# Layer 0 attention as one pipeline over four batches, with the projections in pieces between its steps

**Profile.** One profiled execution on the slowest core, in us unless ns is written; L12 is line 12 of the kernel. 1 busy time (PEld: TensorE's weight loads), 2 busy tenths in 40 slices (PEclk: granted clock), 3 DMA queues, 4 the chain that ended last, 5 costly groups with the idle time before them and its releaser, 6 DMA issues. The chain is left out here.

```text
span 1894.9 us, 34550 instructions
## 1 busy us (share of the span) xinstructions
PE 1520.6 (80%) x12068; PEld 1147.8 (61%) x12080; DVE 1095.2 (58%) x2959; ACT 787.2 (42%) x1997; POOL 458.3 (24%) x453
## 2 busy tenths in 40 slices
PE   4999899899899676898494787299645677989996
PEld 2577567567567476576392555199634534579964
DVE  2576566476466553567544766745355713458956
ACT  1454445345345233456122544055322322269911
POOL 3000000000000044321144000155464203434364
PEclk8999999899999878899696999589867889999998
DMA  8000000000000212001223200122210400012211
GB/s 219 2 1 1 9 1 2 1 10 2 1 9 2 65 47 50 18 18 36 74 60 114 74 17 13 42 61 71 54 32 23 136 9 1 1 32 64 61 52 52
DMA packets 84763, 72.81 MB, mean 38 GB/s; under 512 B 13815, under 2 KB 72488, under 8 KB 84086
## 3 DMA queue, kind: packets, MB, share of 16 engines
q1 hardware_dynamic: 74677, 50.27, 9.4%
q0 software_dynamic: 9920, 20.34, 4.6%
HBM read 52.26 MB, written 18.31 MB: 37 GB/s over the span
## 5 line engine op out<-in xcount | busy, mean ns | idle before, releaser
L433 PE MATMUL accs<-shared 128*64 128x128 f32 (+5 forms) x5066 | 422.0, 271 | 62.3 <-DVE shared L1985 47.2
L433 PE MATMUL wide<-shared 128*128 128x128 f32 (+2 forms) x3104 | 415.9, 359 | 32.7 <-ACT shared L1334 24.1
L433 PEld LDWEIGHTS accs<-shared 128*64 128x64 f32 (+3 forms) x5066 | 375.1, 156 | 91.2 <-issue 61.2
L433 PEld LDWEIGHTS wide<-shared 128*128 128x128 f32 (+2 forms) x3104 | 284.5, 182 | 109.0 <-issue 41.0
L1334 ACT ACTIVATE shared<-wide,nm 128x746 f32<-128x746 f32 x240 | 209.8, 879 | 289.1 <-DVE nm L1841 224.2
L1214 POOL TENSOR_TENSOR rstd<-ve,nhalf 128x6 f32<-128x6 f32 x35 | 47.0, 1344 | 906.9 <-DVE ve L1714 894.8
L1841 DVE TENSOR_REDUCE nm<-wide 128x1 f32<-128x746 f32 x192 | 170.4, 928 | 143.0 <-PE wide L433 142.8
L1190 POOL DMA_INDIRECT shared<-xs,idx x172 | 176.8, 1028 | 274.5 <-PE turn L676 140.1
L1334 ACT ACTIVATE shared<-wide,shared 128x128 f32<-128x128 f32 x564 | 158.4, 377 | 103.5 <-PE wide L433 70.9
L555 PE MATMUL turn<-ident,shared 128*128 128x128 f32 x1152 | 169.5, 284 | 13.7 <-DVE shared L1820 12.4
L555 PEld LDWEIGHTS turn<-ident,shared 128*128 128x128 f32 x1152 | 125.8, 143 | 74.5 <-issue 50.3
(11 more groups left out here) (305 smaller groups left out, 2015.4 us busy)
## 6 DMA issues: line engine op xcount, KB each, us to landing
ys<-shared SPq DMA_DIRECT2D x172, 64.0 KB, 1.6
shared<-in_L2w SPq DMA_DIRECT2D x32, 256.0 KB, 5.7
xs<-xn SPq DMA_DIRECT2D x14, 384.0 KB, 3.1
shared<-in_L3w SPq DMA_DIRECT2D x20, 256.0 KB, 5.4
shared<-in_L0w SPq DMA_DIRECT2D x16, 256.0 KB, 4.5
shared<-in_L1w SPq DMA_DIRECT2D x16, 256.0 KB, 4.6
shared<-xs,idx POOLq DMA_INDIRECT x172
w_sh<-in_sh SPq DMA_DIRECT2D x1, 2304.0 KB
```

The source lines that it names most:

```text
L433: return pe.matmul(o, l, r, start=start, stop=stop)
```

**Timings so far.**

| what | value |
|---|---|
| time, median of 3 runs | 1895.87 us (1895.8 to 1899.26) |
| profiled execution, its own time and span | 1896.65 us, 1894.9 us |
| busy TensorE, VectorE, ScalarE, GpSimd over the span | 80%, 58%, 42%, 24% |
| first projection of layer 0 starts, last output projection ends | 42.79 us, 642.15 us |
| TensorE busy from 105 to 180 us, inside the first batch | 73.23 of 75 us, granted clock 1.00 |
| TensorE busy from 60 to 75 us, the start of the first batch | 10.26 of 15 us, granted clock 0.77 |
| TensorE busy from 195 to 210 us, the first boundary | 12.58 of 15 us, granted clock 1.00 |
| TensorE busy from 210 to 225 us | 11.99 of 15 us, granted clock 0.89 |

**Reference program.**

```python
def attention0(x, w_q, w_k, w_v, w_out, b_out):      # x: layer norm of h, [4, 746, 128]
    q, k, v = x @ w_q, x @ w_k, x @ w_v              # each [4, 746, 8 * 64]
    s = einsum('qhd,khd->qhk', q / sqrt(64), k)      # in each batch, for each head
    e = exp(s - max(s, axis=-1))
    o = einsum('khf,qhk->qhf', v, e) / e.sum(axis=-1)
    return o.reshape(4, 746, 512) @ w_out + b_out    # added to h
```

**Patch.** The units of all batches form one list of 96, ordered by batch, then by pair of heads, then by tile. The projections of the next pair are cut into six pieces (two halves each of q, k and v), one behind each step, through the buffer `turn[1]`, and ScalarE empties all of them; only the six of the very first pair come ahead. The tiles qT, kT and v0 hold two pairs instead of four. A group of four units is now four tiles of one or two pairs, so the output projection waits until all pairs of a tile are done, and is made for two tiles at a time, at three places per batch, the first one inside the batch and the others 3 and 4 steps into the next. The `SIDE` steps shift with it. The new lines of the diff (`-` lines of the long hunks, which stand in the code above, are left out):

```diff
-SIDE = {"A0": ((3, 4, 5, 6, 7), (10, 11, 12))}
+SIDE = {"A0": ((6, 7, 8, 9, 10), (12, 13, 14))}
 PAIRS = H0 // 2
+UNITS = NT * PAIRS
+N0 = B * UNITS
...
-        qT, kT = part(4 * TP, 4, TP), part(4 * TP, 4, TP)
-        v0 = part(NT * 512, NT, 512)
+        qT, kT = part(2 * TP, 2, TP), part(2 * TP, 2, TP)
+        v0 = part(2 * TP).rearrange("p (u j c) -> p u j c", u=2, j=NT)
...
+        oT0 = part(PAIRS * TP, PAIRS, TP)
+        rs0, rT0 = part(512), part(512)
...
-            rs0, rT0, oT0 = part(512), part(512), part(512, NF, P)
...
+        def out_group(b, i):
+            return b * UNITS // 4 + (4 if i == 0 else 5)
+        def out_jobs(s):
+            return [(b, i) for b in range(B) for i in range(3) if s == b * UNITS + (23, 27, 28)[i]]
...
 # TensorE
+            def project0(n, i, ring):
+                b, hp = divmod(n, PAIRS)
+                if i == 0 and hp == 0:
+                    turned("A0", b)
+                opened(ring)
+                half, cols = i % 2, slice(hp * P, (hp + 1) * P)
+                if i < 4:
+                    ins = mm(ring.t[:, 0:HALF], W["wq" if i < 2 else "wk"][:, cols], xs(b, half * HALF, HALF))
+                else:
+                    for j in range(3):
+                        ins = mm(ring.t[:, j * P:(j + 1) * P], xs(b, (3 * half + j) * P, P), W["wv"][:, cols])
+                filled(ring, ins, ("P0", n, i))
...
+            def turn_probs(u, q):
+                ring = turn[q % 2]
...
+            def values(u):
+                n, t = divmod(u, NT)
+                if t == 0:
+                    moved("P0", n, 4)
+                    moved("P0", n, 5)
...
+                g, c = divmod(u, 4)
+                if c == 0:
+                    opened(accs[g % 2])
...
+            def out_proj(b, i):
+                g = out_group(b, i)
+                moved("O0", g)
+                opened(accs[g % 2])
+                for t in (2 * i, 2 * i + 1):
+                    for c in range(PAIRS):
+                        ins = mm(accs[g % 2].t[:, (t % 2) * P:(t % 2 + 1) * P], oT0[:, c, t * P:(t + 1) * P],
+                                 W["wo"][:, c, :], c == 0, c == PAIRS - 1)
+                filled(accs[g % 2], ins, ("Y0", b, i))
...
+            norm_turn("A0", 0)
+            for i in range(NT):
+                project0(0, i, turn[i % 2])
+            for s in range(N0 + 5):
+                if s < N0:
+                    scores(s)
+                for b, i in out_jobs(s):
+                    out_proj(b, i)
+                if 1 <= s < N0 + 1:
+                    turn_probs(s - 1, 0)
+                    turn_probs(s - 1, 1)
+                if s >= 5 and (s - 5) % 4 == 0 and s < N0 + 2:
+                    scale_turn((s - 5) // 4)
+                if 2 <= s < N0 + 2:
+                    values(s - 2)
+                if 1 <= s < N0 + 1:
+                    turn_probs(s - 1, 2)
+                if s < N0 - NT:
+                    project0(s // NT + 1, s % NT, turn[1])
+                if s < N0:
+                    side_turns("A0", *divmod(s, UNITS))
...
 # ScalarE
+            def project0(n, i, ring):
+                lo, hi = i % 2 * HALF, (i % 2 + 1) * HALF
+                dst = (qT[:, n % 2, lo:hi], kT[:, n % 2, lo:hi],
+                       flat(v0[:, n % 2, 3 * (i % 2):3 * (i % 2) + 3, :]))[i // 2]
+                evac(ring, ("P0", n, i), dst, ring.t[:, 0:HALF], scale=DH0 ** -0.5 if i < 2 else 1.0)
...
+            for s in range(N0 + 2):
+                if 2 <= s < N0 + 2:
+                    probs_turned(s - 2)
+                if 1 <= s < N0 - NT + 1:
+                    project0((s - 1) // NT + 1, (s - 1) % NT, turn[1])
+                if 1 <= s < N0 + 1:
+                    side_turns("A0", *divmod(s - 1, UNITS))
+                if s < N0:
+                    g, c = divmod(s, 4)
+                    for x in range(2):
+                        from_max()
+                        hd = 2 * c + x
+                        evac(wide[x], ("S0", s, x), halves(p0[:, s % 2, x, 0:T]), wide[x].t[:, :, 0:SC],
+                             ACT.Exp, bias=nm[:, g % 2, hd:hd + 1], accum_out=ssum[:, g % 2, hd:hd + 1])
...
 # VectorE, in the loop over the steps
+                for b, i in out_jobs(s):
+                    ring = accs[out_group(b, i) % 2]
+                    if i == 0:
+                        shift_done(0, b)
+                    add_tiles(h, b * NT + 2 * i, 2, ring, ("Y0", b, i),
+                              ring.t[:, 0:2 * P].rearrange("p (a c) -> p a c", a=2))
+                if s < N0:
+                    side_norms("A0", *divmod(s, UNITS))
```

**Outcome.** New time over old: 0.9847, so faster.

The changed kernel takes 1867.3 us (median of 4 runs, 1864.15 to 1869.51), against 1897.57 us (median of 4) for the kernel before, measured beside it: a ratio of 0.9847, 95% interval 0.983 to 0.9865, or 30.3 us less.

A forecast was written before the change was run, and what follows sets the result against it. The prediction took TensorE to set the pace inside a batch, with the gain at the three batch boundaries. Its terms, 27 - 4 + 4 - 1.5, near 26 us saved, gave 1869 us, range 1856 to 1881 us.

The forecast's parts named there:

- The boundaries: Three places where one batch meets the next: about 9 us of drain and refill each, some 27 us gone.
- Projections between the steps: Projections moved between full TensorE steps keep their cost, except v pieces cut to 128 columns, which take back 4 us.
- the 45 us of waits: If ScalarE's emptying of 90 pieces is not hidden, 0.5 us each, kernel about 1915 us; chance of slower 0.05.
- The norms: Longer steps leave VectorE more room for the norms; with the first batch's shorter wait, 4 us gained together.
- The end: The last two output projections are double ones in series, adding 1 to 2 us at the end.
- the shorter first start: First batch waits for only a quarter of its projections; with the room for norms, 4 us gained together.

**Why the prediction was right in its time, and wrong in two of its terms.**

The forecast was 1869 us, 1856 to 1881; the kernel took 1867.3 us. The way that it named, the drains and refills at the three batch boundaries disappear, is the main cause: with them put back alone, 23 of the 30 us are lost. But that the sum came within 2 us was in part luck: two terms that were off by 5 us and more took each other back. Below, a step is what TensorE does between the scores of one unit and those of the next, and a piece is half of one pair's q, k or v projection, put behind a step; a plain step has neither norms nor an output projection nor turned reciprocals in it.

- **The boundaries, forecast at 27 us: 23 measured, by a run that puts back a little less.** With the overlap of batches alone undone, the changed kernel took 1890.09 us. At its three boundaries the scores of the same four units are spread over 29.4, 28.5 and 29.3 us instead of 18.07; less 3.2 us for the two output projections that move into this stretch, that is 8.1, 7.2 and 8.0 us. The forecast subtracted the work between two full steps from their distance in the kernel before, 35.7 less 26.8 us, about 9 a boundary. It left out four transposes (32 stand in that stretch, its sum has 28), 0.5 us a boundary. Against that, the kernel before waited for things that the run does not put back: 1.25 us at each boundary for VectorE to empty the last projection, and 2.95 instead of 2.14 us for the first exponentials, while the run waits 0.61 us more for a second output projection in series. By these waits the old boundaries cost some 4 us more than 23, near the forecast; that is an estimate and no run of its own. Nor is all of that waiting: right after the waits for the first exponentials TensorE's granted clock in the kernel before was 0.50 for 17.1 us over the three boundaries. It was busy for 15.4 of them, with scores that took 2.86 us instead of 1.53, which costs it some 8 us (an estimate: half of 15.4).
- **Projections between the steps "cost what they cost before", but for 4 us: mis-sized, 9 us.** The 4 us were for the narrower v pieces; the q and k pieces went in at their old price. In the block before the attention sixteen q and k products of 384 columns took 10.60 us, 0.66 each. As a piece in a plain step one costs 5.43 - 4.57 = 0.86 us, and so does a v piece; over 44 such steps that is 0.20 us more each, some 9 us. In a step that also turns the reciprocals, where the later transposes give VectorE time, a piece costs 5.61 - 4.97 = 0.64. The reason is a serial loop: scores, two maxima on VectorE, two copies on VectorE, then the piece, which needs the buffer that the second copy empties, then the next scores: in the trace of the changed kernel a second copy ends at 165.43 us and the weights of the piece are loaded at 165.48. With half of the maximum left out the plain step fell to 5.17 us and the kernel to 1850.45 us, while the same cut took a plain step of the kernel before only from 4.57 to 4.53 us. That TensorE sets the pace inside a batch was right for the kernel before; the change handed part of it to VectorE. The forecast looked at what comes behind the piece (ScalarE emptying it, put at 0.7 us and measured at 0.49 for 384 columns, which is indeed hidden: the 45 us of waits that it feared did not come) and not at what the piece itself waits for.
- **The norms, part of 4 us for "longer steps leave VectorE more room": too small, as the new places were not priced.** The new places for the norms, alone in the kernel before, take 11.4 us off (1885.6 against 1896.98 us). The old place put the copy of the reciprocals beside an addition on GpSimd; that copy took 2.03 us instead of 0.43 in three places, and the transposes behind it waited 1.51 us instead of 0.24. The rest is spread over shorter waits of a few tenths up to 0.8 us in the steps with norms and logits. The longer steps come on top: the steps with norms and logits cost 26 us over plain ones in the kernel before, 17 with the new places alone and 14 in the changed kernel, so that the room itself is worth some 3 us. Putting the old places into the changed kernel cost 14 us, but that run also made two jobs of VectorE collide, and only 1.15 us a batch are cleanly the place's.
- **The end** was about as forecast, 1 to 2 us: from the last scores to the last output projection pass 18.22 us instead of 13.37, of which some 3 us are output projections that stood between steps before. The last two of them stand in series at 2.02 us each with 0.6 us between them.

Boundaries 23, places 11 and pieces -9 make 25 of the 30 us. The terms were measured in different kernels, so that they need not add up exactly. What the traces show beside them is some 4 us more at the old boundaries, some 3 for the norms in longer steps and 2 the other way at the end; the shorter first start is left as well. No run tests one of these alone.

**What to carry to other kernels.**

When a stage of a pipelined loop starts again for every batch, the distance between the last full step of one batch and the first of the next, less the work in it, is a good price for merging the loops: here it gave 27 us where 23 were measured. Before work is placed into the steps of such a loop, look up who empties the buffer that it goes through and when: VectorE, busy for 57% of the span, was the one that a piece waited for. And work on the side is priced by its neighbours: norms and logits moved by two or three steps were worth 11 us, where the whole change was worth 30.

**What the runs showed of the hardware that was not expected.**

VectorE's copy of 512 columns from SBUF to SBUF, 0.43 us by itself, took 2.03 us when it was issued 0.06 us behind a 1.81 us addition on GpSimd, and ended 0.28 us after it; a product with one operand in PSUM that ran beside the same addition kept its 0.69 us. The Trainium skill, "SBUF — State Buffer", section "Who interferes with whom", says that the two engines share one pair of ports, that a copy in a two-port mode and a GpSimd instruction exclude each other, that the one issued second waits for the whole of the other, and that an instruction of VectorE with at most one SBUF input outside those modes is not concerned. That the copy was held up and the product was not agrees with this. The copy ended 0.28 us after the addition, less than the 0.43 us that it takes by itself, so the rows do not settle whether it stood behind the whole of the addition; which ports and which mode were used stands in no row.

When TensorE's weight load for a piece waited 0.18 us for VectorE's copy, the piece itself became longer too: 0.84 us from its start to the next scores, against 0.74 when its weights were loaded 0.11 us ahead (165.49 to 166.33 in the changed kernel, and 83.90 to 84.64 with half of the maximum left out). The Trainium skill, "TensorE: Matmul & The Clock Gate", section "Architectural detail: the array is 16× 32×32, not 1× 128×128", says that TensorE's queue can pull weight loads ahead of products in flight; in these two rows it does so only where the load's instruction isn't held by a wait.
